# Two-layer graph kernel: longer phases in blocks of two tiles, and two chunks carried in PSUM from phase to phase

## The chip, the cores and the metric

The kernel runs as one program on the 8 cores of one Trainium2 chip. The metric is device time in microseconds (us) of the slowest core. The cores do not talk to each other: each computes 512 of the 4096 output rows, from its own rolled copy of the inputs.

## The reference, cut to what matters

```python
# x: (4096, 256), adj: (4096, 4096), float32
# layer 0
deg  = sum(adj, axis=1)
dinv = (deg + 1.0) ** (-0.5)
aug  = dinv[:, None] * (adj + eye) * dinv[None, :]
x    = layernorm(x + relu(aug @ x @ weight))
# layer 1
a1 = sigmoid(concat([adj @ x, x]) @ Wa.T + ba);  b1 = sigmoid(concat([adj @ x, x]) @ Wb.T + bb)
h  = x @ W_sa
e  = where(adj != 0, exp(-leaky_relu(s_left[:, None] + s_right[None, :], 0.01)), 0)
x_a = (e / (sum(e, axis=1) + 1e-5)) @ h;  x_b = adj @ (x @ W_gcnb) + b_gcnb
out = layernorm(x + sigmoid(a1 * x_a + b1 * x_b))
```

Every core needs layer 0 for all 4096 nodes, and layer 1 for its own 512 rows only.

## The kernel before, in words

**Tiling.** The 4096 nodes are 32 tiles of 128 (the contraction) and 8 chunks of 512 (the output columns of a product). Layer 0 is `aug @ (x @ w)`: a unit "L" multiplies, for one chunk and a group of tiles, the stationary operand (the rows y = x @ w of these tiles times dinv) with the transposed block of adj. Each operand is split into a high part in fp32r (a rounded float32) and the low rest, so a product is three matmuls of 512 columns: hi x hi, hi x lo, lo x hi. A tile in a chunk is 2 halves of D times 3, six matmuls. A unit "Y" makes y for a batch of tiles, from xt and w0. In the last phase units "A" (adj @ x1) and "E" (the exponentials) of layer 1 are mixed in.

**Phases.** The stationary operand needs dinv, and dinv needs the row sums of adj, so the contraction is walked in phases (`PHASES`, L40): eight of two tiles, two of four, and the last of eight. In a phase all 8 chunks are multiplied with the phase's tiles; `chunk_order` (L64) and `groups` (L71: at most four tiles a unit) give the units. After a chunk's last unit of a phase its two PSUM banks (one for each half of D) are added to agg in SBUF by VectorE (`keep`, L593; a plain copy in phase 0). Chunks alternate between the bank pairs "l" and "a". The last phase starts with chunk 0.

**Row sums.** The part of a row to the right of the tile is loaded in pieces of up to 1024 columns (`row_pieces`, L76) and summed by ScalarE (L843). The part to the left comes out of the blocks of earlier phases: GpSimd adds the blocks' columns into deg_left (`left_sum`, L973 to L986) for every chunk that still lies ahead (`summed`, L59), and TensorE sums over the partitions (`left_degrees`, L494 to L502). For tiles under 4 the whole row is loaded.

**Per unit.** SyncE (SP) loads the block into one of 6 raw places of 1024 columns (`load_block`, L386), which it may reuse once VectorE has made the low part of the old block and GpSimd has summed it. ScalarE makes the high part (L858), VectorE the low part (L591), both into one of 6 part places freed by TensorE. On a diagonal block GpSimd first adds the identity (L967).

**Order at a phase's end.** Everything is in order on each engine. Three units before the end (`AHEAD`) VectorE adds up the degrees (`degrees`, L617 to L625), GpSimd makes dinv (`roots`, L989), ScalarE `stationary_high` (L865) after the last unit's high part, VectorE `stationary_low` (L631) after the last unit's low part, and TensorE waits for it ahead of the next phase. VectorE's program for one unit is:

```python
low(u)
if u.n == START[k + 1] - 1:
    stationary_low(k + 1)
keep_upto(u.n - 2)
if u.n == START[k + 1] - AHEAD:
    degrees(k + 1)
```

so the add of the unit two back stands behind `stationary_low`. A chunk's first matmul waits for the adds that freed its banks (L468). `phase_steps` (L202) spreads the row pieces of the next phase over a phase's units but the last three; SP and ScalarE follow this order. The xt tiles come by `XT_LOADS` (L86) at the third unit of a phase; the last of these loads overwrites the place of weights and waits for rows_ready, which follows the score setup on TensorE (L542) in phase `SETUP`, one unit before its end.

## Time and profile before

| | us |
|---|---|
| three runs, median (lowest, highest) | 577.86 (577.20, 578.46) |
| the profiled execution's own time | 576.86 |
| its span, slowest core (core 7) | 575.0 |
| spans of the eight cores | 570.7 to 575.0 |
| mean granted TensorE clock, eight cores | 0.958 to 0.969 |

The span runs from the first to the last instruction of the core. Busy time of an engine is the time that its records cover; a matmul's record overlaps the next one's, so the pace is read from the distance of starts. The phases of before start at 28.95, 66.3, 93.8, 123.5, 151.4, 177.0, 200.7, 228.5, 261.1, 308.0 and 359.9 us, by TensorE's first matmul of each.

### The profile page before, as it was taken

What the parts mean: (1) busy time and instruction counts of PE and PEld (TensorE: products, weight loads), DVE (VectorE), ACT (ScalarE), POOL (GpSimd) and SP (SyncE); (2) the same over time, 40 slices, a digit from 0 to 9 for tenths busy, and PEclk for the clock granted to TensorE, in tenths of its full rate; (3) what the DMA queues carried; (4) which work ended last, traced back from release to release, by engine and by line L of the source; (5) the groups of instructions that cost most, each with busy time, mean ns of one, the idle gap of its engine ahead of it and who ended that gap; (6) DMA issues with size and microseconds to landing.
All of it is one profiled execution on the core that took longest, in us unless ns stands there. A gap on an engine that the chain in (4) does not pass through costs nothing.

```text
span 575.0 us, 6695 instructions; the slowest of 8 cores (570.7 to 575.0 us)
## 1 busy us (share of the span) xinstructions
PE 502.9 (87%) x2282; PEld 412.6 (72%) x2282; DVE 450.5 (78%) x627; ACT 329.0 (57%) x443; POOL 282.8 (49%) x214
## 2 busy tenths in 40 slices
PE   5169787889898989979999999999899998989894
PEld 4147665667687877858888888888688777867683
DVE  3136979797889999898676577569999998898835
ACT  4655756564846749464564366256777394856601
POOL 0114989899999978295253410035340725417001
PEclk9778999999999999999999999999999999999798
DMA  8999996999899999977699487974253372320000
GB/s 217 244 299 334 278 308 174 324 311 318 228 332 261 299 310 271 326 236 253 221 248 338 104 304 258 319 268 156 74 220 134 123 246 79 141 74 1 0 2 36
DMA packets 30530, 124.64 MB, mean 217 GB/s; under 512 B 4000, under 2 KB 5536, under 8 KB 24864
## 3 DMA queue, kind: packets, MB, share of 16 engines
q1 hardware_dynamic: 30496, 124.21, 68.3%
q8 instruction: 18, 0.29, 0.2%
q14 instruction: 16, 0.13, 0.1%
HBM read 123.67 MB, written 0.52 MB: 216 GB/s over the span
## 4 chain that ended last, share of the span: by engine, by line
PE 30%; POOLq 22%; issue 19%; DVE 10%; POOL 9%; DMA 5%; ACT 4%; DVEq 1%; SPq 0%; ACTq 0%
PE bank_a L489 13%; PE bank_l L489 13%; POOLq L984 11%; POOLq L982 9%; POOL deg_left L997 5%; DVE part_lo L591 4%; DMA pieces<-in_rows 4%; DVE agg L605 2%; DVE sta_lo L631 2%; PE bank_e L517 2%; DMA raw<-in_blocks 1%; POOL dinv L989 1%; ACT part_hi L858 1%; PE bank_e L489 1%; ACT pieces L900 1%
## 5 line engine op out<-in xcount | busy, mean ns | idle before, releaser
L591 DVE TENSOR_TENSOR part_lo<-raw,part_hi 128x1024 fp32r<-128x1024 f32 (+1 forms) x104 | 184.4, 1773 | 55.3 <-ACT part_hi L858 54.7
L858 ACT ACTIVATE part_hi<-raw 128x1024 fp32r<-128x1024 f32 (+1 forms) x104 | 143.6, 1387 | 113.5 <-POOL raw L967 31.1
L980 POOL TENSOR_TENSOR deg_left<-deg_left,raw 128x512 f32<-128x512 f32 (+1 forms) x100 | 176.9, 1769 | 20.7 <-DMA raw<-in_blocks 7.0
L489 PE MATMUL bank_l<-part_hi,sta_hi 128*128 128x512 f32 x288 | 116.2, 404 | 26.2 <-ACT sta_hi L865 12.5
L489 PE MATMUL bank_a<-part_hi,sta_hi 128*128 128x512 f32 x272 | 108.3, 398 | 26.6 <-DVE agg L605 17.1
L489 PE MATMUL bank_l<-part_hi,sta_lo 128*128 128x512 f32 x288 | 114.0, 397 | 0.0
L489 PE MATMUL bank_l<-part_lo,sta_hi 128*128 128x512 f32 x288 | 114.0, 396 | 0.0
L489 PE MATMUL bank_a<-part_lo,sta_hi 128*128 128x512 f32 x272 | 106.6, 392 | 0.0
L489 PE MATMUL bank_a<-part_hi,sta_lo 128*128 128x512 f32 x272 | 106.5, 392 | 0.0
L843 ACT ACTIVATE pieces<-pieces 128x1024 f32<-128x1024 f32 (+3 forms) x80 | 77.7, 971 | 32.3 <-DMA pieces<-in_rows 31.6
L997 POOL TENSOR_TENSOR deg_left<-deg_left,nodes 128x256 f32<-128x256 f32 x32 | 35.8, 1149 | 101.5 <-ACT deg_left L882 101.5
L489 PEld LDWEIGHTS bank_l<-part_hi,sta_hi 128*128 128x128 f32 x288 | 55.0, 191 | 40.8 <-DVE part_lo L591 13.0
L489 PEld LDWEIGHTS bank_a<-part_hi,sta_hi 128*128 128x128 f32 x272 | 51.6, 190 | 42.9 <-issue 25.7
L489 PEld LDWEIGHTS bank_l<-part_hi,sta_lo 128*128 128x128 f32 x288 | 55.1, 191 | 12.2 <-DVE sta_lo L631 0.3
L489 PEld LDWEIGHTS bank_l<-part_lo,sta_hi 128*128 128x128 f32 x288 | 55.1, 192 | 11.4 <-DVE part_lo L591 0.6
L605 DVE TENSOR_TENSOR agg<-bank_l,agg 128x512 f32<-128x512 f32 x84 | 54.4, 682 | 9.2 <-PE bank_l L489 8.0
L489 PEld LDWEIGHTS bank_a<-part_hi,sta_lo 128*128 128x128 f32 x272 | 51.5, 189 | 11.0
L489 PEld LDWEIGHTS bank_a<-part_lo,sta_hi 128*128 128x128 f32 x272 | 51.6, 190 | 10.3
L605 DVE TENSOR_TENSOR agg<-bank_a,agg 128x512 f32<-128x512 f32 x74 | 47.9, 680 | 3.2 <-PE bank_a L489 3.2
L989 POOL TENSOR_TENSOR dinv<-degp,half 128x2 f32<-128x2 f32 (+2 forms) x11 | 14.8, 1344 | 70.7 <-DVE degp L624 43.9
L489 PE MATMUL bank_e<-part_hi,sta_hi 128*128 128x512 f32 x80 | 33.0, 413 | 4.1 <-DVE part_lo L591 4.1
L631 DVE SCALAR_TENSOR_TENSOR sta_lo<-nodes,dinv,sta_hi 128x256 fp32r<-128x256 f32 x32 | 31.3, 1031 | 4.0 <-ACT sta_hi L865 4.0
(114 smaller groups left out, 598.3 us busy)
## 6 DMA issues: line engine op xcount, KB each, us to landing
pieces<-in_rows SPq DMA_DIRECT2D x66, 512.0 KB, 9.8
raw<-in_blocks SPq DMA_DIRECT2D x64, 512.0 KB, 9.7
raw<-in_blocks SPq DMA_DIRECT2D x32, 1024.0 KB, 7.2
...
nodes<-in_xt SPq DMA_DIRECT2D x4, 512.0 KB, 8.7
...
```

What stands on the lines that cost most here:

```text
L489: ins = pe.matmul(banks[h][:], sta[:, s, h * P:(h + 1) * P], mov[:, cols], start=first and n == 0, stop=last and n == len(order) - 1)
L517: ins = pe.matmul(banks_of(u)[j // 2][:, (j % 2) * D:(j % 2 + 1) * D], sta[:, at], mov[:, h, :], start=h == 0 and m == 0, stop=h == H - 1 ...
L591: dve.tensor_tensor(part(part_lo, u), source(u), part(part_hi, u).bitcast(F32), ALU.subtract).then_inc(lo_ready, 1)
L605: dve.tensor_tensor(agg[:, u.i, h, :], banks[h][:], agg[:, u.i, h, :], ALU.add).then_inc(kept[h], 1)
L631: ins = dve.scalar_tensor_tensor(out=sta_lo[:, t % STA, :], in0=nodes[:, t, :], scalar=dinv[:, t:t + 1], in1=sta_hi[:, t % STA, :].bitcast ...
L843: act.activation(piece, piece, ACT.Copy, accum_out=deg_parts[:, st, w:w + 1]).then_inc(row_done, 1)
L858: act.activation(part(part_hi, u), source(u), ACT.Copy).then_inc(hi_ready, 1)
L980: ins = pool.tensor_tensor(to, p, q, ALU.add)
L982: pool.drain()
L984: pool.drain()
L989: pool.tensor_tensor(dinv[:, a:b], degp1[:, a:b], half[:, 0:b - a], ALU.pow).then_inc(dinv_ready, 1)
L997: pool.tensor_tensor(val[:, r, :], val[:, r, :], nodes[:, RT * c + r, :], ALU.add).then_inc(added, 1)
```

## The change

`PHASES` has two phases of two tiles, five of four tiles and the last of eight. Except in the last phase, a group is always two tiles, so a four-tile phase has two units for each chunk, one behind the other, and no unit of four tiles is left ahead of the last phase. The order of the chunks is written out (`ORDER`): the last two chunks of a phase are the first two of the next, in turned order and in the same banks. Such a chunk's banks are not added to agg at the end of the phase; the accumulation goes on. A chunk's first result is copied and not added, in whatever phase it ends (`COPIED`). The left sums always take whole blocks, since phases now end with a chunk. Loads of xt, the early y batches and the score setup are moved to the phases that answer to the old ones; the setup from phase 6 (tiles 12, 13) to phase 5 (tiles 16 to 19). The y batches of tiles 4 to 7 are one batch of four tiles instead of two of two.

```diff
--- before.py
+++ after.py
@@ -37,7 +37,7 @@
 EPS = 1e-5
 SLOPE = 0.01
 
-PHASES = [(0, 2), (2, 4), (4, 6), (6, 8), (8, 10), (10, 12), (12, 14), (14, 16), (16, 20), (20, 24), (24, 32)]
+PHASES = [(0, 2), (2, 4), (4, 8), (8, 12), (12, 16), (16, 20), (20, 24), (24, 32)]
 LAST = len(PHASES) - 1
 FIRST_SUMMED = 1
 LAG = 3
@@ -61,16 +61,31 @@
     return i >= FIRST_SUMMED and k < phase_of(RT * i + RT - 1)
 
 
+ORDER = [(6, 5, 4, 3, 2, 0, 7, 1), (1, 7, 5, 4, 3, 0, 6, 2), (2, 6, 0, 7, 1, 4, 5, 3), (3, 5, 0, 7, 1, 6, 2, 4),
+         (4, 2, 7, 0, 6, 1, 3, 5), (5, 3, 4, 0, 1, 2, 7, 6), (6, 7, 5, 4, 3, 2, 0, 1), (0, 1, 2, 3, 4, 5, 6, 7)]
+
+
+def carried_in(k, i):
+
+    return k > 0 and i in ORDER[k][:2]
+
+
+def carried_out(k, i):
+
+    return k < LAST and i in ORDER[k][-2:]
+
+
 def chunk_order(k):
 
-    if k == LAST:
-        return list(range(CHUNKS))
-    return sorted(range(CHUNKS), key=lambda i: (i < FIRST_SUMMED or i not in chunks_of(k + 1), not summed(k, i), -i))
+    for m in range(LAST):
+        assert set(ORDER[m][-2:]) == set(ORDER[m + 1][:2]) and sorted(ORDER[m]) == list(range(CHUNKS))
+    return list(ORDER[k])
 
 
 def groups(k):
     a, b = PHASES[k]
-    return [(t, min(t + RT, b)) for t in range(a, b, RT)]
+    step = RT if k == LAST else 2
+    return [(t, t + step) for t in range(a, b, step)]
 
 
 def row_pieces(k):
@@ -81,10 +96,10 @@
 
 
 
-EARLY_Y = 4
-
-XT_LOADS = [(0, 2, -2), (2, 8, -1), (8, 12, 3), (12, 16, 5), (16, 20, 6), (20, 24, 8), (24, 32, 9)]
-SETUP = 6
+EARLY_Y = 3
+
+XT_LOADS = [(0, 2, -2), (2, 8, -1), (8, 12, 2), (12, 16, 3), (16, 20, 4), (20, 24, 5), (24, 32, 6)]
+SETUP = 5
 
 X_LOADS = [(0, 8, 0), (8, 24, 3), (24, 32, 6)]
 
@@ -110,7 +125,8 @@
         self.tiles = groups(k)[g] if kind == "L" else BATCHES[b][1:] if kind == "Y" else (RT * c, RT * c + RT)
         self.count = self.tiles[1] - self.tiles[0]
         self.width = self.count * (D if kind == "Y" else CHUNK)
-        self.ends = kind == "L" and g == len(groups(k)) - 1
+        self.starts = kind == "L" and g == 0 and not carried_in(k, i)
+        self.ends = kind == "L" and g == len(groups(k)) - 1 and not carried_out(k, i)
         self.diagonal = kind == "L" and self.tiles[0] // RT == i
         self.summed = kind == "L" and summed(k, i)
 
@@ -121,7 +137,7 @@
     for k in range(LAST):
         of_phase = [Unit("L", k, i, g) for i in chunk_order(k) for g in range(len(groups(k)))]
         for m, b in enumerate(batches_of(k + 1) if k + 1 >= EARLY_Y else []):
-            of_phase.insert(4 + 2 * m, Unit("Y", b=b))
+            of_phase.insert(8 + 4 * m, Unit("Y", b=b))
         units += of_phase
 
 
@@ -160,12 +176,15 @@
             u.load = loads[u.place]
             place += places
         if u.kind == "L":
-            u.result = result
-
-            u.bank = ("l" if result % 2 == 0 else "a") if u.k < LAST else LAST_BANKS[u.i]
-            if u.g == 0:
-                held[u.bank], u.after = result, held.get(u.bank)
-            result += u.ends
+            if u.k == LAST:
+                u.bank = LAST_BANKS[u.i]
+            else:
+                u.bank = "la"[(ORDER[u.k].index(u.i) + u.k) % 2]
+            if u.starts:
+                u.after = held.get(u.bank)
+            if u.ends:
+                u.result = held[u.bank] = result
+                result += 1
             if u.diagonal:
                 diagonals += 1
                 u.diagonals = diagonals
@@ -176,7 +195,10 @@
 
 
 UNITS = plan()
+BASE = sum(u.ends for u in UNITS) - CHUNKS
+COPIED = {next(u.n for u in UNITS if u.kind == "L" and u.i == i and u.ends) for i in range(CHUNKS)}
 START = [next(u.n for u in UNITS if u.kind == "L" and u.k == k) for k in range(LAST + 1)] + [len(UNITS)]
+DRAINED = {next(u.n for u in UNITS if u.ends and u.k == k) for k in range(LAST + 1)}
 POS = {(u.kind, (u.i, u.g) if u.kind == "L" else u.c): u.n - START[LAST] for u in UNITS[START[LAST]:]}
 
 TURN = [POS["L", (c + 1, 0)] for c in range(CHUNKS - 1)] + [POS["A", CHUNKS - 1 - LAG]]
@@ -352,7 +374,7 @@
             if u.kind == "L":
                 return {"l": bank_l, "a": bank_a, "e": bank_e}[u.bank]
             if u.kind == "Y" and u.n < START[0]:
-                return [(bank_e + bank_t)[u.n]]
+                return [bank_e[0:1], bank_e[1:2], bank_t][u.n]
             return bank_a if u.kind == "A" else bank_e
 
         def sta_slot(u, t):
@@ -456,7 +478,7 @@
             def unit(u):
                 hi, lo = part(part_hi, u), part(part_lo, u)
                 banks = banks_of(u)
-                first = u.g == 0 if u.kind == "L" else u.c == 0
+                first = u.starts if u.kind == "L" else u.c == 0
                 last = u.ends if u.kind == "L" else u.c == CHUNKS - 1
                 if u.n > START[0]:
                     pe.wait_ge(lo_ready, u.n + 1)
@@ -469,7 +491,7 @@
                         if u.bank == "e" and h == 1:
                             pe.wait_ge(row_kept, 1)
                     elif u.kind in "AE" and first:
-                        pe.wait_ge(kept[h], CHUNKS * LAST + LAST_BANKS.index(u.kind.lower()) + 1)
+                        pe.wait_ge(kept[h], BASE + LAST_BANKS.index(u.kind.lower()) + 1)
                     trio = ((sta_hi, hi), (sta_hi, lo), (sta_lo, hi))
                     order = [(t, j) for t in range(u.count) for j in range(len(trio))]
                     if u.n == START[0] and h == 0:
@@ -520,8 +542,8 @@
 
             def turn(c):
 
-                pe.wait_ge(kept[0], CHUNKS * LAST + c + 1)
-                pe.wait_ge(kept[1], CHUNKS * LAST + c + 1)
+                pe.wait_ge(kept[0], BASE + c + 1)
+                pe.wait_ge(kept[1], BASE + c + 1)
                 if c == 0:
                     pe.wait_ge(eye_in, 16)
                 if c:
@@ -592,14 +614,14 @@
 
             def keep(u):
                 banks = banks_of(u)
-                if u.result % CHUNKS == 0:
+                if u.n in DRAINED:
                     dve.drain()
                 for h in range(H):
                     if h == 0:
                         dve.wait_ge(sums_ready, u.result + 1)
                     else:
                         dve.wait_ge(unit_used, u.n + 1)
-                    if u.k == 0:
+                    if u.n in COPIED:
                         dve.tensor_copy(agg[:, u.i, h, :], banks[h][:]).then_inc(kept[h], 1)
                     else:
                         dve.tensor_tensor(agg[:, u.i, h, :], banks[h][:], agg[:, u.i, h, :], ALU.add).then_inc(kept[h], 1)
@@ -695,8 +717,10 @@
                 low(u)
             for u in UNITS[:START[0]]:
                 dve.wait_ge(unit_used, u.n + 1)
-                dve.tensor_copy(nodes[:, u.tiles[0]:u.tiles[1], :].rearrange("p t d -> p (t d)"),
-                                banks_of(u)[0][:, 0:u.width]).then_inc(y_kept, 1)
+                t0, t1 = u.tiles
+                for j in range(0, t1 - t0, 2):
+                    ins = dve.tensor_copy(nodes[:, t0 + j:t0 + j + 2, :].rearrange("p t d -> p (t d)"), banks_of(u)[j // 2][:])
+                ins.then_inc(y_kept, 1)
             degrees(0)
             low(UNITS[START[0]])
             stationary_low(0)
@@ -950,7 +974,7 @@
 
             act.wait_ge(logits_ready, 1)
             act.activation(gate[:], logit[:], ACT.Tanh, scale=0.5).then_inc(gates_ready, 1)
-            act.wait_ge(sums_ready, CHUNKS * (LAST + 1) + 1)
+            act.wait_ge(sums_ready, BASE + CHUNKS + 1)
             act.activation(own_e[:, 0, :], bank_e[0][:], ACT.Copy).then_inc(first_kept, 1)
             for r in range(RT):
                 act.wait_ge(mix_ready, r + 1)
@@ -969,9 +993,8 @@
 
             def left_sum(u):
                 raw_loaded(pool, u)
-                first = max(0, PHASES[u.k][1] - RT * u.i) * P
-                to = deg_left[:, u.i - FIRST_SUMMED, first:]
-                tile = [raw_block(u)[:, t * CHUNK + first:(t + 1) * CHUNK] for t in range(u.count)]
+                to = deg_left[:, u.i - FIRST_SUMMED, :]
+                tile = [raw_block(u)[:, t * CHUNK:(t + 1) * CHUNK] for t in range(u.count)]
                 if u.k == 0:
                     terms = [(tile[0], tile[1])] + [(to, b) for b in tile[2:]]
                 else:
```

## Rows read from the trace of the kernel before

**Rows 1.** The page, busy time of the engines over the span.

```profile
PE 502.9 (87%) x2282; PEld 412.6 (72%) x2282; DVE 450.5 (78%) x627; ACT 329.0 (57%) x443; POOL 282.8 (49%) x214
```

**Rows 2.** Table of windows, cut at phase starts: us, busy (x instructions), PEclk, DMA, GB/s.

```profile
0.00:66.30 66.30, 37.37 (x144) 29.55 (x145) 31.24 (x42) 39.37 (x61) 19.08 (x19) 0.85 0.95 275
66.30:85.00 18.70, 16.84 (x76) 13.65 (x75) 14.72 (x20) 8.73 (x13) 16.34 (x11) 1.00 0.99 298
66.30:93.80 27.50, 23.08 (x102) 18.30 (x100) 22.94 (x28) 13.60 (x21) 24.23 (x19) 1.00 0.84 252
93.80:151.40 57.60, 47.90 (x213) 37.89 (x212) 49.09 (x59) 35.47 (x55) 51.87 (x34) 1.00 0.93 290
151.40:261.10 109.70, 101.45 (x475) 84.25 (x474) 102.69 (x127) 67.36 (x104) 87.60 (x55) 0.98 0.92 283
177.00:200.70 23.70, 23.70 (x114) 19.87 (x112) 22.55 (x31) 15.46 (x26) 21.72 (x17) 1.00 0.99 293
261.10:359.90 98.80, 98.39 (x480) 83.13 (x480) 69.16 (x68) 53.53 (x63) 32.27 (x22) 1.00 0.76 252
```

**Rows 3.** The chain that ended last, in order of time: start, us, what.

```profile
59.18 2.09 POOLq L982
...
169.06 1.59 POOL dinv L989
...
177.35 2.72 PE bank_l L489 x12
...
224.41 1.74 PE bank_t L542 x8
```

**Rows 4.** The waits, 63.7 to 261.1: us in total, times, longest.

```profile
PE bank_a L489 <- DVE agg L605: 17.1, 9, 4.1
...
PE bank_l L489 <- DVE agg L605: 5.3, 6, 2.2
```

**Rows 5.** Timeline around the starts of phases of four tiles: start, us, instruction.

```profile
243.14 0.95 PE L501 MATMUL bank_t<-ones,deg_left 128*128 128x1 f32 x8
...
244.37 1.02 POOL L989 TENSOR_TENSOR dinv<-degp,half 128x4 f32<-128x4 f32 x1 [7.91 <-DVE degp L624]
...
246.21 1.70 ACT L865 ACTIVATE sta_hi<-nodes,dinv 128x256 fp32r<-128x256 f32 x4
...
248.86 1.21 DVE L591 TENSOR_TENSOR part_lo<-raw,part_hi 128x1024 fp32r<-128x1024 f32 x1
...
249.99 5.78 DVE L631 SCALAR_TENSOR_TENSOR sta_lo<-nodes,dinv,sta_hi 128x256 fp32r<-128x256 f32 x4
...
256.52 0.77 PE L489 MATMUL bank_a<-part_hi,sta_hi 128*128 128x512 f32 x1 [4.12 <-DVE agg L605]
...
296.59 4.79 DVE L631 SCALAR_TENSOR_TENSOR sta_lo<-nodes,dinv,sta_hi 128x256 fp32r<-128x256 f32 x4
```

**Rows 6.** Groups by line and shape, 66.3 to 261.1: busy, mean ns, idle before.

```profile
L980 POOL TENSOR_TENSOR deg_left<-deg_left,raw 128x512 f32<-128x512 f32 x79 | 142.9, 1809 | 13.1 <-issue 4.8 <-DMA raw<-in_blocks 2.4
...
L605 DVE TENSOR_TENSOR agg<-bank_l,agg 128x512 f32<-128x512 f32 x56 | 36.2, 682 | 0.8
```

**Rows 7.** Groups by line and shape, POOL, whole span.

```profile
L980 POOL TENSOR_TENSOR deg_left<-raw 128x512 f32<-128x512 f32 x7 | 9.0, 1281 | 18.3 <-DMA raw<-in_blocks 17.8 <-DMA eye_sb<-in_eye 0.5
```

**Rows 8.** Timeline ahead of the last phase.

```profile
339.07 1.84 PE L501 MATMUL bank_t<-ones,deg_left 128*128 128x1 f32 x16
...
342.60 3.63 POOL L989 TENSOR_TENSOR dinv<-degp,half 128x8 f32<-128x8 f32 x1 [20.33 <-DVE degp L624]
...
346.72 3.30 ACT L865 ACTIVATE sta_hi<-nodes,dinv 128x256 fp32r<-128x256 f32 x8
346.86 2.29 DVE L591 TENSOR_TENSOR part_lo<-raw,part_hi 128x2048 fp32r<-128x2048 f32 x1 [2.14 <-ACT part_hi L858]
...
350.05 3.25 DVE L631 SCALAR_TENSOR_TENSOR sta_lo<-nodes,dinv,sta_hi 128x256 fp32r<-128x256 f32 x8 [0.89 <-ACT sta_hi L865]
```

**Rows 9.** The page, DMA issues: KB each, median us to landing.

```profile
raw<-in_blocks SPq DMA_DIRECT2D x64, 512.0 KB, 9.7
```

## The prediction

> **What bounds the kernel now.** I read the page's busy shares first, then a table of windows cut at the starts of phases, then the waits, then the chain that ended last, then two phase boundaries instruction by instruction.
>
> TensorE (PE) is the busiest engine, 502.9 us or 87% of the 575.0 us span [rows 1]. The table of windows says where it is not full. In 261.1 to 359.9, which are exactly the two four-tile phases, PE is busy 98.39 of 98.8 us; in 66.3 to 261.1 (phases 1 to 7, two tiles each) it is not, and VectorE (DVE), GpSimd (POOL) and the DMA rings are nearly as full as PE: in 93.8 to 151.4 DVE 49.1, POOL 51.9, PE 47.9 of 57.6 us at a DMA share of 0.93 [rows 2]. Only one two-tile phase runs without a gap: 177.0 to 200.7, 23.7 us, PE busy all of it [rows 2]. That is PE's own time for 8 units of 2.72 us [rows 3], one y batch of two tiles (some 1.45 us, the remainder) and two left-degree columns. Without the y batch it is 22.3. So PE's floor for phases 1 to 7 is 2 x 22.3 (phases 1, 2) + 4 x 23.7 + 25.2 (phase 7 with a four-tile batch) + 1.7 for the score setup [rows 3] = 166.3 us, against 194.8 spent: **28.5 us are lost there**, and that is all that this change can win back behind 66.3 us.
>
> The waits of that stretch name it: PE waits for DVE's add into agg 17.1 + 5.3 us [rows 4]. But why is the add late? The longest case (4.12 us) is the last unit of a phase, at 256.52 [rows 5]: DVE runs in order, and stationary_low of the next phase stands in its program ahead of the add that frees the bank. Stationary_low in turn waits for dinv, which POOL makes after its left sums; the chain runs on POOL without a break from 59 to 169 us and ends in a dinv [rows 3]. So the small phases are held by POOL and, with shares of 0.92 to 0.99 (0.84 in phase 1), by DMA [rows 2]; DVE passes the stall on.
>
> **The change, part by part.** Taken against the profiled execution (span 575.0, time 576.86, 1.0 below the median 577.86).
>
> 1. *Adds into agg.* Results go from 88 to 50 (six per phase in seven phases, eight in the last), so 76 of 176 halves go: 76 x 0.68 us [rows 6] = 52 us of DVE work, 13.6 us for every four tiles up to 16. DVE had 49.1 of 57.6 us; with 35.5 it no longer limits. I cost this at nothing by itself, because PE's time below is the sum of PE's floor and of what else is late.
>
> 2. *Left sums on POOL.* For tiles 4 to 7 there were 26 adds (two of half width), now 24; one dinv instead of two. An add of 512 takes 1.81 us among DVE's work [rows 6], 1.28 alone [rows 7]. With 0.13 between them I use 1.94 per add, so 12 summed units are 46.6 us plus some 3.5 for four diagonal adds: 50 us, still more than PE's 47.5 for the phase (2 x 22.3 + 2.9 of y). For tiles 8 to 11: 20 adds, 42 us; 12 to 15: 16 adds, 35 us; both under PE. *Rule:* POOL's adds and DVE's two-input subtraction each stretch when they meet, 1.28 against 1.81 us, and four stationary_low take 5.78 us beside adds where eight take 3.25 with POOL idle [rows 5 to 8]. The Trainium skill, SBUF — State Buffer, section "Who interferes with whom", calls the shared pair of ports an exclusive lock. By that a four-tile boundary would cost 1.6 us of DVE where POOL is idle and several times that where it is not; the trace agrees.
>
> 3. *The first long row load.* Phase 2 now needs the rows of four tiles (16 pieces, four of half width, 7.34 MB) during phase 1, where 3.67 MB were loaded. Up to the last of these pieces SP must bring w0 and xt 1.3 MB, rows of tiles 0 to 3 8.4, rows 4 to 7 7.3, eight blocks of phase 0 and five of phase 1 6.8: 23.9 MB. At 66.3 us 18.2 MB had come (66.3 x 275 GB/s); the rest at 298 GB/s, the rate of 66.3 to 85.0 at a share of 0.99, takes 19.1 us, at 252, the mean of the phase, 22.6 [rows 2]. I take 86.5, nearer to the full share. Then: ACT's sum and the degrees 1.5 (88); POOL's diagonal of chunk 0 and the left sum ahead of it 5.3, dinv 1.0 (94.3); ACT's stationary_high 1.7 (96.2); DVE's stationary_low x4 5.3, between 1.6 and 5.8 (101.5); the add that the last unit's bank waits for, 0.7 (in a phase with one unit a chunk it is still behind stationary_low); the last unit 2.7. **Phase 2 starts at 105, against 93.8: 11 us later.** The Trainium skill, HBM Reference, section "Specifications (TRN2)", gives some 358 GB/s per core; by it the load would end 3 us sooner and the whole sum be 3 us lower, but full-share windows here show 293 to 298 [rows 2].
>
> 4. *Phase 2 (tiles 4 to 7).* POOL ends phase 1's last two units at 102 and needs 50 more; the dinv for the next phase stands two units before its end, at 144.5. Dinv 1.0, ACT 1.9, DVE 5.3, the next low part 1.3: 154.0. PE's floor gives 152.5. DMA: 15.2 MB at 298 from 87 on is done by 143. Start of phase 3: **154, against 151.4**.
>
> 5. *Boundaries from there.* The two carried chunks mean that no bank is waited for across the boundary, and the last add comes four units before the end. What PE then waits for is the chain: left degrees 0.95, dinv 1.02, ACT up to 1.0 for what it is at and 1.70, DVE 4.8 to 5.8, low part 1.3 [rows 5] = 11.0 to 11.8 us, against 0.95 + four units of 2.72 = 11.8 on PE. I take 0.3 us a boundary. Two phases of 47.5 + 0.3: phase 5 (tiles 16 to 19) starts at **249.6, against 261.1**. The 11.5 us gained are the 28.5 and the 1.7 of setup, which moves on, less the 16.4 that stay in phase 1 (105 - 66.3 - 22.3) and 2.3 behind it.
>
> 6. *Phases 5 and 6.* They were full of PE work and stay so; the blocks are only halved. The two took 98.8 us [rows 2]; the score setup moves into phase 5, +1.7, and its boundary costs 0.3. SP now waits at the third unit of phase 6 for rows_ready, which comes one unit before phase 5 ends, ahead of a 1 MB xt and of all later blocks, where it had been long satisfied. PE has three units (8.2 us); xt and block need 5.4 us at 290 GB/s or 9.7, the median landing of one block [rows 9], plus 2.4 for high and low: 0 to 4 us, I take 1.5.
>
> 7. *The last boundary.* It was covered by four units of 5.44 us; now by four of 2.72. Chain: degrees 1.84 + 0.2, dinv of 8 columns 3.63, ACT 3.30, DVE 3.25, and the low part of a 2048 block 2.29 [rows 8] = 14.9 with the gaps; PE has 1.84 + 10.9 = 12.7. **2.2 us late** where nothing was. So the last phase starts at 249.6 + 98.8 + 1.7 + 0.3 + 1.5 + 2.2 = 354.1, against 359.9.
>
> Behind it nothing differs but two banks that are already held; I cost it at nothing, since DVE's four adds at that boundary also go. Sum: 354.1 - 359.9 = -5.8. Span 569.2, time 571.1, on the median's scale **572.1 us**.
>
> **The rivals.**
> - *Less lost at the start.* POOL or DMA was held back by small phases, phase 2 starts by 97 (8 us) and nothing stalls behind it (6.1: the 1.5 of phase 2, three times 0.3, 1.5 and 2.2). For it: POOL waits 13 us in that stretch, and the share falls to 0.84 in phase 1 [rows 2, 6]. Against it: 23.9 MB. It gives 572.1 - 14.1 = 558; with half of it 565.
> - *Slower.* POOL lags at the boundary. It decides once POOL's left sum of the fourth-last unit ends over 0.5 us after PE has begun the last four. Then every us of lag is paid at each of four boundaries, in the start of the next phase where no bank slack helps. One unit's sum (3.9 us) at four boundaries is 15.6, less the 2.4 counted there: +13, 585. For it: the unbroken POOL chain [rows 3]. Against it: from tile 8 on POOL has 5 us of room per phase. With half of it, 579.
> - *No change.* DMA sets the pace until tile 12 (share 0.99, 293 GB/s in 177.0 to 200.7 [rows 2]), and the xt wait costs its 4 us: 15.2 and 14.2 MB take 51.9 and 48.5 us where I have 49.0 and 47.8, so +2.9, +0.7 and +2.5: 578.
>
> **How the numbers follow.** Forecast 0.50 (566 to 576), the better case 0.23, no change 0.12, slower 0.15. 0.2% is 1.2 us, about what a measurement of this kernel can tell. Faster takes the forecast but for its top edge, and the better case: 0.73; same 0.08; slower 0.19. The range leaves out the far ends of the better and the slower case: 560 to 583.
>
> **What would show it.** Right: phase 2 starts between 101 and 109; PE has no wait for agg behind it; phases of 47 to 48 us; a gap of 1 to 4 us at the start of the last phase, with low part or sta_lo as the releaser; 0.68 x 76 us gone from DVE. Wrong: phase 2 before 98 (the bytes were no bound), gaps over 2 us at each boundary released by sta_lo (POOL lags), or a gain or loss behind the start of the last phase.

## The result, and the profile after

The changed kernel takes 594.57 us (median of four runs, 593.41 to 597.48) against 578.16 before: ratio **1.0293, 95% interval 1.0253 to 1.0333**. The forecast was 572.1 (range 560 to 583), so it missed in size and in sign. The profiled execution took 594.18 us, its span 592.4.

The page of the changed kernel, busy time over the span, answers to [rows 1]. VectorE has lost some 18 us net and GpSimd 19, and TensorE has gained 12, which is no added work (the same 2282 matmuls) but pace: matmuls after a gap run at the lower clock.

```profile
PE 515.1 (87%) x2282; PEld 421.0 (71%) x2282; DVE 432.2 (73%) x558; ACT 331.5 (56%) x456; POOL 263.4 (44%) x205
```

Windows of the changed kernel, core 0 (length, then busy time of PE, PEld, DVE, ACT and POOL, granted clock, DMA share, GB/s); they answer to [rows 2]. Each is cut 0.45 us ahead of the end of TensorE's last unit of a phase, so the wait at a boundary stands in the row behind it. The first row is phase 0, the second phase 1, then come phases 2 to 6.

```profile
29.64:65.87 36.23, 28.32 (x94) 20.65 (x95) 23.52 (x27) 24.25 (x37) 15.46 (x13) 0.83 0.95 299
65.87:110.38 44.51, 31.37 (x106) 23.70 (x105) 25.67 (x27) 26.00 (x44) 26.10 (x19) 0.81 0.98 300
110.38:157.80 47.42, 47.42 (x226) 39.84 (x224) 37.80 (x35) 30.80 (x45) 42.27 (x28) 1.00 0.95 293
157.80:208.85 51.05, 49.25 (x225) 40.86 (x224) 40.83 (x36) 30.07 (x46) 38.56 (x25) 0.97 0.93 272
208.85:260.88 52.03, 49.25 (x226) 40.87 (x224) 44.14 (x37) 30.55 (x42) 31.95 (x23) 0.97 0.91 275
260.88:316.74 55.86, 51.95 (x234) 43.12 (x232) 42.12 (x43) 23.98 (x37) 25.94 (x19) 0.94 0.52 170
316.74:375.38 58.64, 52.31 (x258) 43.27 (x256) 34.91 (x41) 31.16 (x42) 13.25 (x11) 1.00 0.79 268
```

Phase 1 takes 44.5 us where before had 27.5, at a DMA share of 0.98 and a granted clock of 0.81. Phase 2, taken so, is just PE's floor (47.42 of 47.42 us busy). The next two rows are 3.6 and 4.6 us longer; phases 5 and 6 are some 7 us over the 49 and 51 us that PE needs for them. The forecast had 0.3 us for a boundary and 1.5 for SP's wait.

One core hides part of it, so this table has the start of each stage as the mean over the eight cores' traces, each taken at TensorE's first matmul of the stage, and how far the changed kernel is behind (+) or ahead (-). Lengths of phases are differences of such starts from here on, so a wait at a boundary now counts in the phase ahead of it.

| stage begins | before | changed | behind | forecast |
|---|---|---|---|---|
| tile 4 | 94.1 | 109.2 | +15.1 | +11.2 |
| tile 8 | 150.4 | 159.2 | +8.8 | +2.6 |
| tile 12 | 201.9 | 209.7 | +7.8 | -1.4 |
| tile 16 | 259.8 | 261.4 | +1.6 | -11.5 |
| tile 20 | 307.2 | 313.4 | +6.2 | |
| tile 24 (last phase) | 358.6 | 370.8 | +12.2 | -5.8 |
| mean span | 572.7 | 585.5 | +12.8 | |
| slowest core's span | 575.0 | 592.4 | +17.4 | -5.8 |

The forecast for tile 12, 201.8 us, is held here against 203.2, not against the 200.7 of the list of starts ahead of the prediction: on core 7 of before TensorE ends its last unit at 200.9 and then waits 2.16 us for VectorE's add, so the first matmul of tile 12 comes at 203.20. The phase that the prediction called free of gaps has its gap at its end.

Three places make the loss: the start of tile 4, the two phases from 16 to 23 (+10.6 us, where the prediction had them 5.7 longer), and, new, a spread between cores, 578.6 to 592.4 us, which takes the slowest 6.9 us from the mean where it was 2.3.

**Tile 4.** Timeline of the changed kernel around its start, core 0:

```profile
90.09 0.61 ACT L867 ACTIVATE pieces<-pieces 128x512 f32<-128x512 f32 x1
...
96.24 1.02 POOL L1012 TENSOR_TENSOR dinv<-degp,half 128x4 f32<-128x4 f32 x1 [0.45 <-DVE degp L646]
...
97.29 1.71 ACT L889 ACTIVATE sta_hi<-nodes,dinv 128x256 fp32r<-128x256 f32 x4 [1.96 <-POOL dinv L1012]
...
99.93 5.79 DVE L653 SCALAR_TENSOR_TENSOR sta_lo<-nodes,dinv,sta_hi 128x256 fp32r<-128x256 f32 x4
...
105.64 1.27 DVE L627 TENSOR_TENSOR agg<-bank_l,agg 128x512 f32<-128x512 f32 x2
```

The chain is nearly the one forecast: the last row sum ends at 90.8 (forecast 88), dinv at 97.3 (94.3), sta_lo runs to 105.7 (101.5), then the add for which the last unit waits. One link is another: POOL is done with its left sum and waits 0.45 us for VectorE's degrees. On this core the row sums were 2.8 us later and the rest 3.1 us longer; 1.7 of them are the last unit, which takes 4.4 us and not 2.7, as its matmuls come at the lower clock behind a wait of 3.8 us.

**A boundary.** The same view at the start of phase 4 (tile 12), to be held against [rows 5], then TensorE's own rows there, and the window before phase 6:

```profile
197.47 0.95 PE L523 MATMUL bank_t<-ones,deg_left 128*128 128x1 f32 x8
...
200.48 1.94 POOL L1012 TENSOR_TENSOR dinv<-degp,half 128x4 f32<-128x4 f32 x1 [3.99 <-DVE degp L646]
...
202.45 1.71 ACT L889 ACTIVATE sta_hi<-nodes,dinv 128x256 fp32r<-128x256 f32 x4 [2.92 <-POOL dinv L1012]
...
204.19 5.69 DVE L653 SCALAR_TENSOR_TENSOR sta_lo<-nodes,dinv,sta_hi 128x256 fp32r<-128x256 f32 x4 [1.52 <-ACT sta_hi L889]
...
209.81 4.50 DVE L613 TENSOR_TENSOR part_lo<-raw,part_hi 128x1024 fp32r<-128x1024 f32 x2
```

```profile
208.85 0.39 PE L511 MATMUL bank_l<-part_lo,sta_hi 128*128 128x512 f32 x1
209.08 0.39 PE L511 MATMUL bank_l<-part_hi,sta_lo 128*128 128x512 f32 x1
212.24 0.47 PE L511 MATMUL bank_l<-part_hi,sta_hi 128*128 128x512 f32 x1 [2.78 <-DVE part_lo L613]
...
213.57 0.63 PE L511 MATMUL bank_l<-part_lo,sta_hi 128*128 128x512 f32 x1
214.00 0.63 PE L511 MATMUL bank_l<-part_hi,sta_lo 128*128 128x512 f32 x1
```

```profile
305.00:315.00 10.00, 10.00 (x46) 8.34 (x45) 8.04 (x8) 5.69 (x10) 9.26 (x7) 1.00 0.08 30
```

From the left degrees to the first matmul of phase 4 are 14.8 us, where PE has 11.8. It stands still 2.8 us, for the low part that VectorE makes behind sta_lo, and its matmuls then follow at the lower clock, 0.43 us apart instead of 0.23: with the gap the first unit takes 7.3 us, where 2.7 and 2.8 make 5.5. This is the worst core at this boundary; on the other seven the same stretch takes 13.1 to 13.2 us, PE waits 1.1 to 1.2, and the first unit takes its usual 2.8. The mean waits of the eight cores are 2.35 us at tile 8, 1.3 at tile 12, 3.9 at tile 16, 0.75 at tile 20 and 1.0 at tile 24, each for a low part. At tile 16 VectorE also makes a_rep, 2.93 us, behind sta_lo.

In the window 305 to 315 DMA is idle, 30 GB/s: SP waits for rows_ready. The waits of SP say how long, 15.4 us, where the changed kernel's L400 is load_xt's wait:

```profile
SPq L400 <- PE bank_t L564: 15.4, 1, 15.4
```

### The profile page after: what moved, and what is told of

It reads as the page before. It is cut to its first block, busy times and chain, and to the rows that moved or that the text cites. A ratio compares the mean times of both kernels' runs of the same rounds, so it can differ in the third digit from the quotient of the medians.

```text
span 592.4 us, 6600 instructions; the slowest of 8 cores (578.6 to 592.4 us)
## 1 busy us (share of the span) xinstructions
PE 515.1 (87%) x2282; PEld 421.0 (71%) x2282; DVE 432.2 (73%) x558; ACT 331.5 (56%) x456; POOL 263.4 (44%) x205
## 4 chain that ended last, share of the span: by engine, by line
issue 33%; POOLq 31%; PE 15%; POOL 9%; DVE 8%; ACT 3%; DVEq 1%; ACTq 0%
POOLq L1007 16%; POOLq L1005 13%; PE bank_l L511 6%; PE bank_a L511 6%; POOL deg_left L1020 4%; DVE part_lo L613 3%; POOL raw L991 1%; POOL deg_left L1003 1%; POOLq L1043 1%; DVE agg L627 1%; DVE product L681 1%; PE bank_e L539 1%; PE bank_e L511 1%; ACT pieces L924 1%; DVEq L673 1%
## 5 line engine op out<-in xcount | busy, mean ns | idle before, releaser
L613 DVE TENSOR_TENSOR part_lo<-raw,part_hi 128x1024 fp32r<-128x1024 f32 (+1 forms) x120 | 204.4, 1727 | 74.7 <-ACT part_hi L882 74.0
L1003 POOL TENSOR_TENSOR deg_left<-deg_left,raw 128x512 f32<-128x512 f32 x94 | 155.9, 1659 | 46.6 <-DMA raw<-in_blocks 34.0
L511 PE MATMUL bank_l<-part_hi,sta_hi 128*128 128x512 f32 x288 | 118.7, 413 | 37.8 <-ACT sta_hi L889 12.7
L511 PE MATMUL bank_a<-part_hi,sta_hi 128*128 128x512 f32 x272 | 110.6, 406 | 19.6 <-DVE part_lo L613 12.2
L511 PE MATMUL bank_l<-part_hi,sta_lo 128*128 128x512 f32 x288 | 116.5, 405 | 0.0
L867 ACT ACTIVATE pieces<-pieces 128x1024 f32<-128x1024 f32 (+1 forms) x80 | 79.1, 989 | 38.6 <-DMA pieces<-in_rows 37.9
L511 PEld LDWEIGHTS bank_a<-part_hi,sta_hi 128*128 128x128 f32 x272 | 52.8, 194 | 34.6 <-issue 15.3
L511 PEld LDWEIGHTS bank_a<-part_hi,sta_lo 128*128 128x128 f32 x272 | 52.8, 194 | 11.6
L1012 POOL TENSOR_TENSOR dinv<-degp,half 128x4 f32<-128x4 f32 (+2 forms) x8 | 13.6, 1703 | 88.8 <-DVE degp L646 59.0
L653 DVE SCALAR_TENSOR_TENSOR sta_lo<-nodes,dinv,sta_hi 128x256 fp32r<-128x256 f32 x32 | 35.6, 1172 | 9.8 <-ACT sta_hi L889 9.8
L627 DVE TENSOR_TENSOR agg<-bank_l,agg 128x512 f32<-128x512 f32 x46 | 30.2, 682 | 12.4 <-PE bank_l L511 12.1
L991 POOL TENSOR_TENSOR raw<-raw,eye_sb 128x128 f32<-128x128 f32 x32 | 23.8, 766 | 25.1 <-DMA raw<-in_blocks 24.0
```

The source lines that it names most:

```text
L511: ins = pe.matmul(banks[h][:], sta[:, s, h * P:(h + 1) * P], mov[:, cols], start=first and n == 0, stop=last and n == len(order) - 1)
L613: dve.tensor_tensor(part(part_lo, u), source(u), part(part_hi, u).bitcast(F32), ALU.subtract).then_inc(lo_ready, 1)
L627: dve.tensor_tensor(agg[:, u.i, h, :], banks[h][:], agg[:, u.i, h, :], ALU.add).then_inc(kept[h], 1)
L653: ins = dve.scalar_tensor_tensor(out=sta_lo[:, t % STA, :], in0=nodes[:, t, :], scalar=dinv[:, t:t + 1], in1=sta_hi[:, t % STA, :].bitcast ...
L867: act.activation(piece, piece, ACT.Copy, accum_out=deg_parts[:, st, w:w + 1]).then_inc(row_done, 1)
L991: ins = pool.tensor_tensor(square, square, eye_sb[:], ALU.add)
```

## The experiments

Ratios are to before; the changed kernel's is 1.0293. Gains and losses in us below are differences of these ratios times before's 578 us. Starts and lengths of phases are means over the eight cores.

| run | what | ratio (95% interval) |
|---|---|---|
| e_rows_half | 8 row pieces of phase 2 left out | 1.0087 (1.0070 to 1.0105) |
| e_setup4 | score setup a phase earlier | 1.0208 (1.0188 to 1.0228) |
| e_four_blocks | units of four tiles in 16 to 23 | 1.0148 (1.0100 to 1.0195) |
| e_mended | both of the last, a_rep in mid-phase | 1.0083 (1.0048 to 1.0119) |
| e_mended_rows_half | and 8 row pieces left out | 0.9914 (0.9883 to 0.9945) |
| e_ahead5 | dinv two units earlier | 1.0262 (1.0237 to 1.0287) |
| e_lead3 | and VectorE's adds one unit later | 1.0278 (1.0257 to 1.0298) |
| e_combined | e_lead3, setup earlier, a_rep in mid-phase | 1.0232 (1.0208 to 1.0257) |
| e_two_to_8 | e_combined, tiles 4 to 7 in two phases | 1.0127 (1.0104 to 1.0150) |
| e_few_sums | left sums of 8 columns | 1.0041 (1.0024 to 1.0057) |
| e_before_few_sums | before, left sums of 8 columns | 0.9712 (0.9693 to 0.9730) |
| e_no_carry | no chunk carried | 1.0336 (1.0308 to 1.0364) |
| e_carry_alone | before, carried chunks | 1.0045 (1.0026 to 1.0064) |
| e_carry_add_first | and the add ahead of stationary_low | 0.9985 (0.9971 to 0.9998) |
| e_hybrid | and before's order in tiles 16 to 23 | 0.9990 (0.9973 to 1.0007) |
| e_hybrid_setup | and a_rep in mid-phase | 0.9993 (0.9979 to 1.0006) |

### The late start of tile 4

```diff
-    ... for st in range(a, b) for w, c in enumerate(range(first, N, PIECE))]
+    ... for st in range(a, min(b, 6) if k == 2 else b) for w, c in enumerate(range(first, N, PIECE))]
```

> Leaves out the right parts of the rows of tiles 6 and 7: 8 of the 16 row pieces of phase 2 (3.7 MB) are neither loaded nor summed. Theory A (phase 2 starts 15 us later than before because these bytes must come first): phase 2 starts at 96 to 100 instead of 104 to 112, and the time falls by 9 to 14 us, to 581 to 586. Rival B (what delays phase 2 is POOL's left sums or the chain through stationary_low in a phase with one unit a chunk): phase 2 starts at 104 or later and the time falls by less than 4 us.

Tile 4 begins at 97.0 (109.2 in the changed kernel), and the time falls by 2.06 points, 11.9 us. All later phases keep their lengths within 0.7 us. So theory A holds: **12 of the 15 us are the row pieces.** The edit takes both their bytes and ScalarE's sums of them; that the bytes set the pace is read from phase 1, where DMA has a share of 0.98 and ScalarE is busy 26.0 of 44.5 us. Where else could they go? e_two_to_8 makes tiles 4 to 7 two phases again, so that the first phase of four tiles is 8 to 11:

```diff
-PHASES = [(0, 2), (2, 4), (4, 8), (8, 12), ...
+PHASES = [(0, 2), (2, 4), (4, 6), (6, 8), (8, 12), ...
```

> As e_combined, but tiles 4 to 7 are two phases of two tiles again, with carried chunks and an order of their own, so that only half of the row pieces must come ahead of phase 2. Theory A (the late start of phase 2 is the largest term, 15 us against before, and e_rows_half gave back 11.6): phase 2 starts at 93 to 97, phase 4 (tile 8) at 149 to 153 where before had 150.2 in the mean over cores and the changed kernel 157.7; the time is 5 to 9 us below e_combined, 568 to 577, which would beat before's 578. Rival G (POOL holds tiles 2 to 7 at the pace of before anyway, and the wait comes back in the two small phases): tile 8 starts at 155 or later, and the time is within 3 us of e_combined.

(In it chunks 0 and 1 enter the last phase in each other's banks, so these two sums come out mixed; the instructions and their number are what the phases need.) Tile 4 begins at 95.5, but the phase of tiles 6 and 7 takes 40.0 us where before has 28.0, and tile 8 begins at 162.0: rival G's late tile 8. The 12 row pieces of tiles 8 to 11 now have to come in a phase of two tiles, and DMA is full there, 315 GB/s at a share of 0.99 from 121.8 to 161.8 us of the slowest core. **The price does not go away, it moves to the last short phase.** That it is these bytes and not POOL, which rival G names, is read from that share; no run leaves them out. The time is 6.1 us below e_combined, as theory A had it, but at 586.9 us 10 above its 568 to 577.

### The phases of tiles 16 to 23

```diff
-SETUP = 5
+SETUP = 4
```

> SETUP is 4 instead of 5: the score setup is one phase earlier, so that rows_ready has long come when SP reaches the 1 MB load of xt in phase 6. Theory A (this wait holds back all later loads; it is the 15.4 us that SP waited, and the seven units around the start of phase 6 took 9.2 us over their 2.72 each): the units at the start of phase 6 lose no more than 3 us, SP's wait for the setup is gone, and the time falls by 5 to 8 us, to 587 to 590. The making of a_rep on DVE (2.9 us) moves to the start of phase 4 and costs the same there. Rival B (DMA is simply saturated around there, the wait is idle time in a queue that has nothing to win): SP's wait goes elsewhere, the time changes by less than 1.5 us.

4.9 us less; SP's wait for the setup is gone, phase 5 takes 48.7 us (52.0), phase 6 54.8 (57.4). Theory A, just short of its range: a_rep moved with the setup, and phase 3, at whose end it now stands, takes 52.8 (50.5).

```diff
-    step = RT if k == LAST else 2
+    step = RT if k >= 5 else 2
```

> The changed kernel, with units of four tiles again in the phases of tiles 16 to 23 (5 and 6); all else is the change. Theory K (what phases 5 and 6 lose, 6.2 and 5.9 us against before in the mean over cores, comes from the block size: four units of 2.72 us instead of 5.44 cover the chain at a phase's end and SP's wait for rows_ready): the last phase starts 4 to 8 us earlier, phase 6 takes 51 to 53 us instead of 57.3, SP's wait for the setup does no harm, the time falls by 5 to 9 us, to 586 to 590. Rival L (the loss comes from the setup's place alone, whatever the blocks): within 2.5 us of 594.6.

8.4 us less. Phase 6 takes 51.8 us (57.4; before has 51.4), the waits at tiles 20 and 24 are gone, and SP's wait for the setup has shrunk to 5.9 us, since the load now stands two long units ahead. Phases 4 and 5, with a_rep between them, keep their 103.8 us (103.7); PE waits 4.95 us at tile 16 (3.9). Theory K for phase 6.

```diff
-                if k == SETUP - 1:
+                    if u.n == START[SETUP] + 5:
                         dve.wait_ge(consts_in, 16 * len(consts))
                         for s in range(2 * H):
                             ins = dve.tensor_scalar(a_rep[:, s, :], ones[:], ...
...
-                if k == SETUP:
+                    if u.n == START[SETUP + 1] + 4:
                         dve.wait_ge(rows_ready, 1)
...
```

> The changed kernel with both things mended that cost time in phases 5 and 6: units of four tiles again from tile 16 on (e_four_blocks, -8.4 us) and the score setup one phase earlier (e_setup4, -4.9 us), with a_rep and score_rows made in the middle of a phase. Theory Q (what remains of the loss is the late start of phase 2 and the starts of phases 3 and 4): phases 5 and 6 take 47 to 49 and 51 to 52 us as in before, the time is 582 to 586. Rival R (the two mends overlap, e_four_blocks alone already covered the wait): 587 to 590.

Phases 4, 5 and 6 take 49.8, 48.7 and 52.6 us, against 51.7, 52.0 and 57.4 (before, for the last two, 47.4 and 51.4), and PE waits 0.4 us at tile 16. The ratio 1.0083 says that of the 2.93 points 2.1 were here. Theory Q.

With the edit of e_rows_half on top of it:

> As e_mended, leaving out the right parts of the rows of tiles 6 and 7 (8 of the 16 row pieces that phase 2 waits for). Theory Q: the terms add, another 11 to 13 us below e_mended, 570 to 574, below before's 579: then the late rows and phases 5 and 6 are the whole of the loss. Rival S (something else holds the changed kernel, the spread between the two cores of a pair among it): 577 or more.

0.9914: 1.7 points less, 9.8 us where theory Q had 11 to 13, and 575.6 us lies between its range and rival S's. The two terms account for the loss and nearly add; tile 24 begins at 355.0, before at 358.6. 0.9914 is no gain over before, which loads the eight pieces that are left out here.

### The boundaries

> AHEAD is 5 instead of 3 in all phases but the first two: degrees, left degrees and dinv of the next phase are made two units (5.4 us) earlier. Theory A (the chain degrees, dinv, sta_hi, sta_lo, low part is 14.8 us long on core 0 and PE has 11.8; the gap of 1.8 to 3.9 us then costs nearly 2 us more at a lower clock): the gaps at the starts of phases 3, 4, 5, 6 and 7 shrink below 1 us but for a_rep's 2.9 at phase 5; the first two units of a phase take 5.5 us together; the time falls by 9 to 14 us, to 581 to 586. Rival B (the rows of the next phase arrive too late for that: DMA is at 0.91 to 0.95 in these phases): DVE then waits for row sums at the degrees and the gaps stay or move; within 3 us of 594.6, or slower.

```diff
-AHEAD = 3
+AHEAD = [3, 3, 5, 5, 5, 5, 5]
...
```

Theory A falls: 1.0262, within the changed kernel's interval, and phases 3 to 5 take 52.7, 52.1 and 50.5 us (50.5, 51.7 and 52.0). The waits at tiles 20 and 24 are gone and the one at tile 16 falls from 3.9 to 2.5 us, but the one at tile 12 grows from 1.3 to 3.9. So the chain from degrees to dinv was not all that held PE. The time is in rival B's range, but around tile 12 VectorE waits for no row sum on core 6, only for ScalarE's high parts. Timeline of e_ahead5 at the start of phase 4, core 6:

```profile
199.72 1.69 ACT L889 ACTIVATE sta_hi<-nodes,dinv 128x256 fp32r<-128x256 f32 x4
...
201.42 3.45 DVE L613 TENSOR_TENSOR part_lo<-raw,part_hi 128x1024 fp32r<-128x1024 f32 x2
...
204.80 5.83 DVE L653 SCALAR_TENSOR_TENSOR sta_lo<-nodes,dinv,sta_hi 128x256 fp32r<-128x256 f32 x4
...
210.55 8.96 DVE L613 TENSOR_TENSOR part_lo<-raw,part_hi 128x1024 fp32r<-128x1024 f32 x4
```

```profile
212.98 0.77 PE L511 MATMUL bank_l<-part_hi,sta_hi 128*128 128x512 f32 x1 [4.07 <-DVE part_lo L613]
```

sta_hi is there at 201.4, but VectorE comes to sta_lo only at 204.8, behind two low parts that it makes beside POOL's adds, and PE waits 4.07 us for the low part behind it. So VectorE's own queue it is? e_lead3 gives it a unit more of room:

```diff
-                    keep_upto(u.n - 2)
+                    keep_upto(u.n - (2 if k < 2 else 3))
```

> As e_ahead5, and from phase 2 on VectorE adds a chunk into agg three units behind instead of two (keep_upto(u.n - 3)), so it may be one unit further ahead of PE when a phase ends. Theory E (with the earlier dinv what is left is VectorE's own queue: from the last add, which waits for PE's 12th unit, it has the add 0.7, two low parts 2.4 to 3.4, stationary_low 5.8, the next low part 2.2, together 11 to 12 us or more against four units of 10.9 us on PE; one unit more of lead takes one low part off this path): gaps at the starts of phases 3 to 5 shrink to under 1.5 us, the time falls by 5 to 10 us below e_ahead5's 593, to 583 to 588. Rival F (VectorE's lead is not set by its adds but by ScalarE's high parts, which wait for blocks and for PE's y batches): the gaps stay, within 2.5 us of 593.

1.0278: theory E falls too, and the waits at tile 12 stay, 3.9 us. Rival F stands in this, that ScalarE's high parts come late, though neither a block nor PE is what they wait for. On core 4 ScalarE's high part of the block before the boundary waits 2.08 and 3.66 us for POOL, which has the diagonal to add and is at a left sum:

```profile
196.52 1.06 ACT L882 ACTIVATE part_hi<-raw 128x1024 fp32r<-128x1024 f32 x1 [2.08 <-POOL raw L991]
201.25 2.95 ACT L882 ACTIVATE part_hi<-raw 128x1024 fp32r<-128x1024 f32 x3 [3.66 <-POOL raw L991]
```

The edits of e_lead3 and e_setup4, with a_rep and the score rows moved as in e_mended (at the sixth unit of both phases), in one kernel:

```diff
-SETUP = 5
-AHEAD = 3
+SETUP = 4
+AHEAD = [3, 3, 5, 5, 5, 5, 5]
...
-                if k == SETUP - 1:
+                    if u.n == START[SETUP] + 5:
```

> As e_lead3, and SETUP is 4, and the making of a_rep and of score_rows on VectorE stands at the sixth unit of phases 4 and 5 instead of at their starts. The parts found should add: 4.5 us from the setup (e_setup4), 3 to 5 us more from a_rep off the boundary (2.9 us and the clock behind it), and what e_lead3 brings. If the terms add up: 577 to 584. If they overlap, since each only moves PE's wait to the next late thing: 585 to 590.

1.0232, 592.8 us: no better than the setup's move alone, above even the second range. The parts do not add here: PE still waits 3.8 us at tile 12.

> Leaves out nearly all of the left sums from phase 2 on: POOL's adds into deg_left take 8 columns of a block instead of 512, so the degrees of tiles 8 and up are too small. POOL is then nearly idle from tile 4 on. Theory C (the boundary is long because stationary_low and the low parts share something with POOL's adds: 5.7 us for four stationary_low beside adds, 2.2 us for a low part that takes 1.2 alone): stationary_low x4 takes 1.6 to 2 us, a low part at the boundary 1.2, the gaps at the starts of phases 3 to 6 are gone but for a_rep (2.9 us at phase 5) and the wait for rows_ready at phase 6; phases 3 and 4 take 47.5 to 48.5 us instead of 50.9 and 50.6; the time falls by 8 to 13 us, to 582 to 587. Rival D (these phases are paced by DMA, which moves 275 GB/s in them): phases 3 and 4 stay at 50 us or more, the time falls by less than 4 us.

```diff
-                to = deg_left[:, u.i - FIRST_SUMMED, :]
+                w = CHUNK if u.k < 2 else 8
+                to = deg_left[:, u.i - FIRST_SUMMED, 0:w]
...
```

1.0041, 14.6 us less; phases 2 to 4 take 47.4 us each, PE's floor, and PE waits at none of the boundaries of tiles 8 to 20. The stalls at boundaries come from POOL's adds, and DMA paces nothing there: theory C, rival D falls. The adds can cost in two ways, by slowing VectorE's instructions and by keeping POOL from dinv and the diagonals; this edit ends both at once, and no run parts them. Groups by line and shape of e_few_sums from 110 to 300 (busy, mean ns), and the same of the changed kernel:

```profile
L613 DVE TENSOR_TENSOR part_lo<-raw,part_hi 128x1024 fp32r<-128x1024 f32 x64 | 76.9, 1227 | 28.7 <-ACT part_hi L882 28.4
...
L653 DVE SCALAR_TENSOR_TENSOR sta_lo<-nodes,dinv,sta_hi 128x256 fp32r<-128x256 f32 x16 | 6.7, 480 | 6.1 <-ACT sta_hi L889 6.1
```

```profile
L613 DVE TENSOR_TENSOR part_lo<-raw,part_hi 128x1024 fp32r<-128x1024 f32 x60 | 99.7, 1695 | 20.7 <-ACT part_hi L882 20.7
...
L653 DVE SCALAR_TENSOR_TENSOR sta_lo<-nodes,dinv,sta_hi 128x256 fp32r<-128x256 f32 x12 | 17.1, 1482 | 4.6 <-ACT sta_hi L889 4.6
```

A stationary_low tile takes 0.48 us instead of 1.48, a low part 1.23 instead of 1.70, so the first way is there. But is that what the change lost against before? The control:

```diff
                 first = max(0, PHASES[u.k][1] - RT * u.i) * P
-                to = deg_left[:, u.i - FIRST_SUMMED, first:]
+                end = CHUNK if u.k < 2 else first + 8
+                to = deg_left[:, u.i - FIRST_SUMMED, first:end]
...
```

> The kernel before, leaving out nearly all of the left sums from tile 4 on (POOL adds 8 columns of a block). It is the control for e_few_sums, which gave back 12.4 of the changed kernel's 16.5 us. Theory C (POOL's adds cost the longer phases more, because four stationary_low beside them stand on the path): before falls by clearly less than 12 us, by 3 to 8. Rival H (POOL's adds hold both kernels alike): before falls by 10 us or more, and the changed kernel's loss against it stays 14 us or more.

0.9712: before gains 16.7 us from the same cut, more than the changed kernel. **Rival H holds:** the sums hold both kernels alike, and without them the changed one is still 1.0041 / 0.9712 = 1.034 of before. The boundary stalls ate gain that the forecast had counted on; they are not the loss against before.

### The carried chunks

```diff
 def carried_in(k, i):
-    return k > 0 and i in ORDER[k][:2]
+    return False
 def carried_out(k, i):
-    return k < LAST and i in ORDER[k][-2:]
+    return False
...
-                u.bank = "la"[(ORDER[u.k].index(u.i) + u.k) % 2]
+                u.bank = "la"[ORDER[u.k].index(u.i) % 2]
```

> No chunk is carried: every chunk is added to agg at the end of every phase (88 - 50 - 12 + ... = 64 results instead of 50), the order of the chunks stays, banks alternate by the place in the order. Theory A (carrying is the good part: it keeps the adds of the last two chunks from standing behind stationary_low, where the next chunk waits for them): each of six boundaries gets longer by one or two halves of an add (0.7 to 1.4 us) and some clock; the time grows by 5 to 12 us, to 600 to 607. Rival B (at a boundary PE waits for stationary_low and the low part anyway, the adds are hidden behind them): within 3 us of 594.6.

1.0336 against 1.0293: 2.5 us, and the intervals overlap; rival B. The other way round, on before:

```diff
 PHASES = [(0, 2), (2, 4), (4, 6), (6, 8), (8, 10), (10, 12), (12, 14), (14, 16), (16, 20), (20, 24), (24, 32)]
+ORDER = [(6, 5, 4, 3, 2, 0, 7, 1), (1, 7, 5, 4, 3, 2, 6, 0), (0, 6, 1, 7, 5, 4, 3, 2), (2, 3, 7, 6, 5, 4, 1, 0),
+         (0, 1, 2, 7, 6, 5, 4, 3), (3, 4, 7, 6, 5, 2, 1, 0), (0, 1, 3, 7, 6, 5, 2, 4), (4, 2, 7, 6, 3, 1, 0, 5),
+         (5, 0, 4, 3, 2, 1, 7, 6), (6, 7, 5, 4, 3, 2, 0, 1), (0, 1, 2, 3, 4, 5, 6, 7)]
...
-        self.ends = kind == "L" and g == len(groups(k)) - 1
+        self.starts = kind == "L" and g == 0 and not carried_in(k, i)
+        self.ends = kind == "L" and g == len(groups(k)) - 1 and not carried_out(k, i)
```

> The kernel before with its own phases, blocks, loads and setup, but with the last two chunks of a phase carried in PSUM into the next, in an order written for its eleven phases: 68 results instead of 88, 27 us of VectorE's adds less. Theory M (the carried chunks help, the longer phases harm): the time is 2 to 8 us below before, 570 to 576. Rival N (before's phases are paced by POOL and DMA and by stationary_low ahead of the one add that is left in its place, so the adds saved were not on the path): within 2 us of 578, or slower where the chunk whose left sums are needed comes third.

1.0045: rival N. 27 us of VectorE's adds are gone and the time is a little longer.

```diff
+                    if PHASES[k][1] - PHASES[k][0] == 2:
+                        keep_upto(u.n - 2)
                     if u.n == START[k + 1] - 1:
                         stationary_low(k + 1)
```

> As e_carry_alone, and in phases of two tiles VectorE adds the sixth chunk into agg ahead of stationary_low instead of behind it. Theory O (the stall at the end of a two-tile phase, 1.6 to 4.1 us in before, is the last unit's bank waiting behind stationary_low): these gaps go, PE instead waits up to 1 us at the start of the next phase, and the time is 4 to 10 us below e_carry_alone. Rival P (the wait only moves to the start of the next phase, since stationary_low then starts later): within 2 us of e_carry_alone.

0.9985, 3.5 us below e_carry_alone, just short of theory O's range. Tile 16 begins at 257.0 (before 259.8), but tiles 16 to 23 take 102.7 us instead of 98.8. (The expectation of e_hybrid has 5.8 us earlier and 6.8 longer; its starts lie ahead of the wait at tile 16.) Is it the order of chunks there?

```diff
-    return k > 0 and i in ORDER[k][:2]
+    return 0 < k < 8 and i in ORDER[k][:2]
...
-    return k < LAST and i in ORDER[k][-2:]
+    return k < 7 and i in ORDER[k][-2:]
```

> Before's phases and blocks, chunks carried and the add ahead of stationary_low only in the phases of two tiles (as e_carry_add_first, whose tile 16 began 5.8 us earlier than before's, while its two four-tile phases took 6.8 us longer), and before's own order of chunks without carrying in the phases of tiles 16 to 23. Theory T (those 6.8 us come from the order, which puts two chunks with left sums at the end of the phase, beside stationary_low): phases 8 and 9 take 47.5 and 51.5 us again, the time is 4 to 7 us below before, 572 to 576. Rival U (the later phases give back what earlier ones gain, in transfers that collide): within 2 us of before.

And with a_rep and the score rows made in mid-phase, as in e_mended but at the fourth unit of the two phases:

> As e_hybrid, and a_rep and score_rows are made on VectorE at the fourth unit of a phase, not between two phases. Theory T: another 1 to 3 us off e_hybrid. Rival U: no difference from e_hybrid beyond 1 us.

Not in the time: 0.9990 and 0.9993, so theory T's 4 to 7 us do not come. Tiles 20 to 23 are back at 51.4 and 51.3 us, but tile 16 begins at 259.7 and 258.7, where before has 259.8, and tiles 16 to 19 take 49.8 us in both, before 47.4. The trace says where the gain goes. PE and VectorE around the start of tile 16, e_hybrid_setup, core 5:

```profile
251.53 0.39 PE L511 MATMUL bank_a<-part_hi,sta_lo 128*128 128x512 f32 x1
256.96 0.76 PE L511 MATMUL bank_l<-part_hi,sta_hi 128*128 128x512 f32 x1 [5.04 <-DVE agg L627]
```

```profile
247.13 5.82 DVE L653 SCALAR_TENSOR_TENSOR sta_lo<-nodes,dinv,sta_hi 128x256 fp32r<-128x256 f32 x4
252.87 3.34 DVE L613 TENSOR_TENSOR part_lo<-raw,part_hi 128x2048 fp32r<-128x2048 f32 x1
256.14 1.27 DVE L627 TENSOR_TENSOR agg<-bank_l,agg 128x512 f32<-128x512 f32 x2
```

PE ends tile 15's work 5 to 6 us earlier than before does (mean over the cores) and then stands still for the add that frees the bank, behind four stationary_low and a low part of 2048 columns: 4.2 to 6.2 us on every core of the two runs, 5.0 and 5.1 in the mean. Before has the same wait one unit earlier, the 4.12 us of [rows 5]. This is rival P's case: the wait moved to the start of the next phase, and it ends no sooner. No version that computes all of the sums is more than 0.2% below before.

## Why the prediction was wrong

The steps that failed are 5 and 6, both by the size of a term. The phases of tiles 4 to 15 with their boundaries took 9.2 us more than forecast and those of tiles 16 to 23 4.9 more, the start of tile 4 came 3.9 later, and a spread between the cores that no step had adds 4.6.

- *What bounds it, steps 1 and 2.* Right in that the adds into agg fell by 51.7 us (126.2 to 74.5), no such add is waited for from phase 2 to the last phase, and it bought nothing by itself (e_carry_alone). VectorE's busy time fell by 18 us only, as its low parts took 24 us more (213.1 to 237.4) and stationary_low 4.5, which the step left out.
- *Step 3, the rows.* Right in mechanism, 4 us short: 109.2 in the mean for 105. e_rows_half gives 12.2 us for half the pieces.
- *Step 4, phase 2.* 49.9 us for 49. Right in size; PE's wait at its end is 2.35 us in the mean for 1.5.
- *Step 5, the boundaries: mis-sized.* 0.3 us each was taken, because the chain came to 11.0 to 11.8 us against 11.8. It measures 13.1 to 15.1 at tiles 8 and 12, and 15.9 with a_rep at tile 16. On core 0 at tile 12 it is 14.8: VectorE comes to the degrees 2.1 us after the left degrees, as a low part and an add stand ahead (the sum had nothing for this), dinv takes 1.94 instead of 1.02, the low part 2.25 instead of 1.3, and the 1.0 us allowed for ScalarE was not needed. The lower clock adds 1.8 us to a gap of 2.8, which the sum left out. Phases 3 and 4 took 50.5 and 51.7 us for 47.8. The sum of two numbers that agree within 0.8 us was read as nearly no stall; its other end was not priced. e_ahead5 shows that the chain named was not the only one at its limit: VectorE's low parts and POOL's diagonal stand beside it. a_rep, 2.9 us of VectorE between phases 4 and 5, was not costed at all; before has it too, between tiles 11 and 12, and waits 2.16 us there.
- *Step 6, SP at rows_ready: mis-sized,* 0 to 4 us with 1.5 taken. SP stood 15.4 us, and PE lost some 7 us over the last two units of phase 5 and the first six of phase 6. The estimate priced the first block only and not the queue, in which row pieces and all later blocks are behind it too: ScalarE has no block for 10.3 us, up to 322.9.
- *Step 7, the last boundary.* PE waits 1.0 us on every core, for 2.2. The mechanism is right.
- *Left out:* the slowest core moved 4.6 us further from the mean. The step "behind it nothing differs" treats eight cores as one.

Summed from the table, measured less forecast: 3.9 (tile 4), 2.3 (phase 2), 3.0 and 3.9 (phases 3, 4), 4.9 (phases 5, 6), 0.6 (last phase), 4.6 (spread): 23.2, which is the 17.4 found and the 5.8 forecast. The 4.6 us of the spread have no cause on record. The "slower" rival named a POOL lag at four boundaries, 579 to 585: the sign was right, the place in part, but the control shows that POOL holds before as well.
